# Two pads of 64 bytes in the SBUF layout of a routed attention block

### What does this kernel compute?

```python
xn = layernorm(x)                                  # x: 1024 x 512 on each core, float32
q, k, v = xn @ Wq.T, xn @ Wk.T, xn @ Wv.T
s = softmax(q @ k.T / sqrt(512)) @ v
routing = (relu(xn @ W1 + b1) @ W2 + b2) * sigmoid(tanh(xn @ Wg1 + bg1) @ Wg2 + bg2)
top = argmax(softmax(routing))                     # one of 16 experts for each token
g = silu(xn * expert_scales[top] + expert_biases[top])
out = x + s * g
```

### Which lines change?

Two tiles that nothing reads or writes are allocated, each of 16 float32 (64 bytes) in every partition: `skew_low` ahead of all tiles, and `skew_high` ahead of `A`. No instruction is added or removed, and only addresses differ.

```diff
     LO = 32
+    SKEW = 16
     GS = 4
...
+        sb("skew_low", [P, SKEW], F32)
         xnT = [sb(f"xnT_{p}", [P, KC, T], F32R) for p in ("hi", "lo")]
         xn = sb("xn", [P, NT, D], F32)
...
         gt = sb("gt", [P, 3, NT], F32)
         sm = sb("sm", [P, 4, NT], F32)
 
+        sb("skew_high", [P, SKEW], F32)
         with ExitStack() as dies:
             A = [sb(f"A_{p}", [P, KC, D], F32R, dies) for p in ("hi", "lo")]
```

### Where does the old version spend its time?

How to read it: one execution, slowest core, us unless ns; L and a number is a source line. 1 busy time by engine, 2 the same in 40 slices (tenths; PEclk the granted TensorE clock), 3 DMA queues, 4 the chain that set the end, 5 groups by cost and what they waited for, 6 DMA issues and landing times.

```text
span 200.5 us, 2174 instructions; the slowest of 8 cores (197.8 to 200.5 us)
## 1 busy us (share of the span) xinstructions
PE 189.6 (95%) x836; PEld 154.8 (77%) x836; DVE 122.1 (61%) x202; ACT 68.3 (34%) x116; POOL 52.6 (26%) x48
## 2 busy tenths in 40 slices
PE   6878899969999999999999999999999999999993
PEld 6546688748888888888888888888878888888893
DVE  2478968984122146516856788978453899932242
ACT  4227743531234312222421766732310495000000
POOL 2366905920000000082420255410000098300000
PEclk9999999988999999999888999988899998889999
DMA  5999800000000000059970000570000101021111
GB/s 139 230 279 323 268 27 0 0 0 0 3 0 2 0 0 0 3 126 193 250 243 25 3 0 0 126 289 4 3 0 0 54 0 54 6 102 52 52 52 52
DMA packets 7434, 14.84 MB, mean 74 GB/s; under 512 B 1408, under 2 KB 1920, under 8 KB 7296
## 3 DMA queue, kind: packets, MB, share of 16 engines
q1 hardware_dynamic: 6272, 10.52, 17.1%
q0 software_dynamic: 1152, 4.19, 8.4%
HBM read 12.61 MB, written 2.10 MB: 73 GB/s over the span
## 4 chain that ended last, share of the span: by engine, by line
PE 83%; DVE 8%; DMA 4%; POOL 1%; SPq 1%; ACT 1%; issue 0%
PE ps L714 55%; PE ps L824 23%; DVE xn L473 6%; DMA xn<-x 4%; PE ps L778 1%; DVE st L464 1%; PE ps L726 1%; PE ps L739 1%; POOL rstd L305 1%; DVE h_lo L456 1%; PE ps L806 1%; PE ps L792 0%; PE ps L799 0%; PE ps L786 0%; POOL rstd L303 0%
## 5 line engine op out<-in xcount | busy, mean ns | idle before, releaser
L824 PE MATMUL ps<-V_hi,PT_hi 128*128 128x512 f32 (+1 forms) x72 | 27.5, 381 | 0.0
L824 PE MATMUL ps<-V_hi,PT_lo 128*128 128x512 f32 (+1 forms) x72 | 27.2, 377 | 0.0
L824 PE MATMUL ps<-V_lo,PT_hi 128*128 128x512 f32 (+1 forms) x72 | 27.1, 377 | 0.0
L714 PE MATMUL ps<-yT_hi,xnT_hi 128*128 128x512 f32 x64 | 26.4, 413 | 0.0
L714 PE MATMUL ps<-yT_lo,xnT_hi 128*128 128x512 f32 x64 | 26.4, 412 | 0.0
L714 PE MATMUL ps<-yT_hi,xnT_lo 128*128 128x512 f32 x64 | 26.4, 412 | 0.0
L328 POOL DMA_INDIRECT rows<-expert_table,expert x8 | 9.2, 1145 | 52.5 <-DVE expert L545 43.7
L341 POOL TENSOR_TENSOR total<-total,st_keys 128x512 f32<-128x512 f32 x12 | 18.0, 1501 | 8.9 <-ACT st_keys L404 8.2
L389 ACT ACTIVATE st_keys<-ps 128x512 f32<-128x512 f32 x16 | 9.6, 598 | 31.5 <-PE ps L714 31.5
L456 DVE TENSOR_TENSOR PT_lo<-st_keys,PT_hi 128x512 fp32r<-128x512 f32 x16 | 18.8, 1188 | 0.0
L824 PEld LDWEIGHTS ps<-V_hi,PT_lo 128*128 128x128 f32 x72 | 14.1, 196 | 2.3
(11 more groups left out here) (109 smaller groups left out, 367.5 us busy)
## 6 DMA issues: line engine op xcount, KB each, us to landing
xres<-x SPq DMA_DIRECT2D x1, 2048.0 KB, 10.9
out<-xres SPq DMA_DIRECT2D x7, 256.0 KB, 2.0
wk_raw<-Wk SPq DMA_DIRECT2D x4, 256.0 KB, 7.0
xn<-x SPq DMA_DIRECT2D x2, 512.0 KB, 8.7
w1g_raw<-W1g SPq DMA_DIRECT2D x4, 256.0 KB, 10.3
xn<-x SPq DMA_DIRECT2D x1, 1024.0 KB, 12.5
wv_raw<-WvT SPq DMA_DIRECT2D x1, 1024.0 KB, 10.9
wq_raw<-Wq SPq DMA_DIRECT2D x3, 256.0 KB, 7.9
```

The costliest lines, as they stand in the source:

```text
L714: mm = pe.matmul(dst, stat(a, k), mov(m, k), start=(k == 0 and s == 0), stop=(k == KC - 1 and s == 2))
L824: mm = pe.matmul(dst, PT[n][a][:, c, first:first + P], V[m][:, c, cols], start=(c == 0 and s == 0), stop=(c == NT - 1 and s == 2))
```

### How long did it take before?

| what | value |
|---|---|
| time, median of 3 runs | 202.51 us (202.39 to 203.87) |
| the profiled execution's own time | 202.32 us |
| its span on the slowest core, and on all cores | 200.5 us; 197.8 to 200.5 us |
| granted TensorE clock, mean of each core | 0.946 to 0.957 |
| PE busy | 189.6 us (95%), 836 matmuls |
| PE weight loads, DVE, ACT, POOL busy | 154.8, 122.1, 68.3, 52.6 us |
| chain that ended last | PE 83%, DVE 8%, DMA 4% |

### What was predicted before the run?

The prediction took TensorE to bound the kernel from 21 us on. V's 96 matmuls add 0.25 us, router, y and scores stay within a nanosecond a step, so 202.51 us becomes 202.8 us, range 201.4 to 204.0.

### What happened to the run time?

Change in run time: -0.56%.

With both pads the kernel takes 201.45 us (median of 31 runs, 200.68 to 202.70), and before it takes 202.51 us (31 runs, 201.85 to 203.87). The ratio is 0.9944, with a 95% interval from 0.9928 to 0.9960: 0.56% faster, or 1.1 us. In the experiments further down some executions were slower than the rest, most of them with a die at a granted clock of 0.86, and are left out of the ratios.

The account below looks back on a forecast made before the run.

Parts of the forecast that it names:

- TensorE bounds the kernel from 21 us on: Whole kernel: TensorE's products at L714 and L824 are 54.8% and 22.9% of the chain of waits; only its matmul step matters.
- Both operands at 64 take 229.2 ns, both at 0 take 226.8: Start addresses modulo 128 bytes: 12 matmuls of attend (both 64) take 2.75 us, 28 steps of V (both 0) 6.35 us.
- the combination that the change spreads: All stages: stationary and moving operand both begin at 64 modulo 128 bytes; claimed not the shortest step, combinations differing about 1%.
- The router, y and the scores stay within a nanosecond of where they are: Matmul steps of router, y and scores: claimed to move by less than a nanosecond when both operands come to 64.
- The scores have a median duration of 394 ns: Scores, stationary at 0 and moving at 64 modulo 128: median 394 ns, against 392 in the router and 389 in V.
- V goes from 226.8 to 229.4 ns: V stage: its 96 matmuls, going from both operands at 0 to both at 64, cost 0.25 us more.
- the mixed combinations: Router, y, scores: one operand at 0, other at 64 modulo 128; if these cost 2.6 ns, 384 matmuls gain 1.0 us.
- The granted clock stays as it is: Whole kernel: the granted clock, 0.95 in the mean, was taken as unchanged.
- Within 1%, at 202.8 us: Whole kernel: 202.8 us forecast from 202.51 us, with chance 0.82 for within 1%.

### Why was the prediction wrong on the direction and right on the size of the band?

The main cause: a stream of 128x512 fp32r matmuls goes on at 226.7 ns a step when the addresses of the moving and the stationary operand differ by a multiple of 256 bytes, and at 229 to 233 ns when 64, 128 or 192 is left over. Before, three stages were off: router and y by 64 bytes (229.2 ns), the scores by 192 (233.3 ns). The pads bring the distance to 0 modulo 256 in all of them, and V and attend had it already. With the pad ahead of A alone, every operand at 0 modulo 128, the kernel was 0.94% faster (0.5 to 1.4%) on a chip at a higher clock, with all steps at 226.7 to 227.5 ns; with that pad 128 bytes longer, all operands still at 0 modulo 128, the scores were back at 233.3 ns and the kernel was 0.41% slower than before (0.12 to 0.69%); 256 bytes longer, it was 0.78% faster (0.5 to 1.06%). The last two were measured on a third chip, at a granted clock of 0.98 to 1.00 as well.

Point by point:

- *TensorE bounds the kernel from 21 us on, and its step from one matmul to the next is all that can matter.* The second half is right. Busy times of the other engines moved by 0.3 us at most, and a shift of all tiles by 128 bytes made no change that is clear of the noise: ratio 1.0001 (0.9957 to 1.0046). The bound holds from 42 us on: from 32.5 to 42.1 us the chain before runs over ScalarE and VectorE, 6.77 us of it on VectorE's xn. That the tiles begin at 0 or 64 modulo 128 bytes, each as the prediction had it, fits every run.
- *Both operands at 64 take 229.2 ns, both at 0 take 226.8.* This is the step that failed. The 229.2 came from one chain piece, 12 matmuls at the very start of attend. Later in attend of the same trace 17 steps take 3.86 us, 227.1 ns, and the median of its undisturbed steps is 226.7. So the combination that the change spreads is as fast as the fastest. The same 12 matmuls take 2.73 us after, 227.5 ns each. Why attend starts slower than it goes on was not shown.
- *The router, y and the scores stay within a nanosecond of where they are.* They did not, and this is the term of the sum that failed with it: the router fell from 229.2 to 226.7 ns, y from 229.2 to 227.5, and the scores from 233.3 to 226.7.
- *The scores have a median duration of 394 ns, against 392 in the router and 389 in V.* Read, and not used. Those medians already sorted the stages: 389 for the distance that the change makes, more for the others. The steps of the scores were not counted; they are 233.3 ns before, the dearest of all, on 192 of the matmuls.
- *V goes from 226.8 to 229.4 ns, 0.25 us more.* It stayed at 226.7.
- *If the mixed combinations are what costs, 384 matmuls gain 1.0 us, 201.5 us in all.* This was set aside as the rival, and it is what happened: 201.45 us. The way is right, but the size is luck, two errors that cancel. At the full clock the saving is larger, 192 x 6.6 ns + 96 x 2.5 ns + 96 x 1.7 ns = 1.7 us. On two other chips, at a clock of 0.98 to 1.00, the pad ahead of A alone gave 0.94% of 197.5 us, 1.9 us, and the same pad 256 bytes longer 0.78% of 197.0 us, 1.5 us. On the chip that gave 202.51 and 201.45 us, 7.1 of the 23.2 us of the first half of the scores and 13.9 of the 24.4 us of the second ran at a granted clock of 0.81 before (means of the cores), and there seven steps take 1.83 us before and 1.84 after. So the scores saved 0.19 and 0.29 us of a possible 1.27.
- *The granted clock stays as it is.* Nearly: the means of the cores are 0.946 to 0.957 before and 0.940 to 0.959 after. But from 78 to 101 us it was 0.935 before and 0.916 after, one execution each. In the first half of the scores 1.9 us more ran at the lower clock, which at 262 for 226.7 ns a step cost 0.26 us, an estimate. Whether the faster stream brings the fall forward, or the two executions differ by chance, was not tried.
- *Within 1%, at 202.8 us.* Within 1% is right. But 0.3 us more was forecast, and 1.1 us less was measured: 202.8 us was 1.35 us too high.

The Trainium skill, "TensorE: Matmul & The Clock Gate", in the steps of Part 2, says of the two SBUF read ports that "Loading the next tile's weights doesn't steal SBUF read bandwidth from the running matmul." At a distance of a multiple of 256 bytes nothing here speaks against it; at the others the step is 2.5 to 6.6 ns longer, and the measurement decides: the two streams are not without effect on each other at every pair of addresses. Whether it is in the reading of the two operands that the time is lost was not shown. Nor was it separated whether it is the weights of the same matmul or those of the next, loaded meanwhile, that must agree with the moving operand, since both have the same remainder inside a stage.

### What carries over to other kernels?

Where TensorE is the bound and each matmul has a weight load of its own, look at the step from start to start by stage, at the full clock, over a dozen matmuls in the middle of the stage. If stages of equal shape differ by 1 to 3%, compare the SBUF addresses of their two operands modulo 256, and let a small pad bring the distance to 0. It costs 64 bytes of each partition here, as the pad ahead of A is enough, and a pad of the wrong length, or one that parts another pair, gives back what it brings: moving yT alone took 1.2 us from the scores and gave 0.46 back in attend.

### What did the runs show of the hardware that was not expected?

The step of back-to-back 128x512 fp32r matmuls, each with its weight load, by the moving operand's address less the stationary one's, modulo 256 (medians over 12 steps on eight cores, at the full clock):

| distance | where | ns a step |
|---|---|---|
| 0 | V in all kernels; attend in all but the first half with yT moved; the router and the scores with both pads, or the second alone at 64 or 320 bytes; the scores with yT moved | 226.7 |
| 0 | y, with both pads, or the second alone at 64 or 320 bytes | 227.5 |
| 64 | router and y before, with the first pad alone, with all tiles shifted by 128, and with yT moved | 229.2 |
| 128 | the scores, the router and y with the pad of 192 bytes; first half of attend with yT moved | 232.5 to 233.3 |
| 192 | the scores before, with the first pad alone, and with all tiles shifted by 128 | 233.3 |

At 64 the step is 2.5 ns longer than at 0, and at 192, which is 64 the other way, 6.6 ns. But 64 was met only in the router and y and 192 only in the scores, so it was not separated whether the distance or the stage makes that difference. At 128 both kinds of stage take 232.5 to 233.3 ns. The absolute remainder had no effect that was seen: with both operands of every stage at 0, or both at 64, modulo 128 the steps are the same. Other types and widths, and distances that are not a multiple of 64 bytes, were not tried. Where the granted clock was 0.81 the steps of the scores were about 262 ns both before, at a distance of 192, and after, at 0, so the distance had no price there.
